# Reordering the drain of a retention layer in the first two stages of a fused two-layer network kernel

**Trace summary.** How to read it: one execution, slowest core, us unless ns; L and a number is a source line. 1 busy time by engine, 2 the same in 40 slices (tenths; PEclk the granted TensorE clock), 3 DMA queues, 4 the chain that set the end, 5 groups by cost and what they waited for, 6 DMA issues and landing times. The chain is left out here.

```text
span 1855.9 us, 70687 instructions
## 1 busy us (share of the span) xinstructions
PE 1766.4 (95%) x30348; PEld 1139.0 (61%) x30348; DVE 1461.7 (79%) x1677; ACT 1161.2 (63%) x2031; POOL 1186.8 (64%) x1285
## 2 busy tenths in 40 slices
PE   7988999999999999999999999999999999998788
PEld 6855665566566566566566556656656656655456
DVE  6488788788877878887878878888887887886385
ACT  4356667666765765765766766666576676675454
POOL 1069677687677777767767767777776776774000
PEclk9899999999999999999999999999999999999899
DMA  4023222323222323223323223223223232222021
GB/s 148 1 55 79 56 68 66 96 64 79 66 68 69 90 69 81 62 55 90 79 64 80 64 63 98 68 66 80 71 56 91 70 78 67 66 65 74 1 63 53
DMA packets 87669, 128.94 MB, mean 69 GB/s; under 512 B 26776, under 2 KB 32800, under 8 KB 87360
## 3 DMA queue, kind: packets, MB, share of 16 engines
q1 hardware_dynamic: 87360, 124.43, 25.8%
HBM read 25.70 MB, written 1.11 MB: 14 GB/s over the span
## 5 line engine op out<-in xcount | busy, mean ns | idle before, releaser
L486 POOL TENSOR_TENSOR lent<-t,lent 128x1024 f32<-128x1024 f32 x192 | 455.4, 2372 | 386.4 <-DVE lent L950 386.4
L477 POOL TENSOR_TENSOR lent<-lent,rn 128x512 f32<-128x512 f32 x384 | 396.4, 1064 | 13.8
L617 PEld LDWEIGHTS sc_ps<-shared,v_win 64*64 64x64 f32 x12288 | 199.2, 136 | 147.1 <-issue 146.1
L788 ACT ACTIVATE sq<-qk_ps 128x1024 f32<-128x1024 f32 x192 | 196.2, 1022 | 94.8 <-PE qk_ps L554 94.1
L569 PEld LDWEIGHTS ring<-ident,lent 128*128 128x128 f32 x1536 | 176.9, 141 | 117.9 <-issue 79.5
L569 PE MATMUL ring<-ident,lent 128*128 128x128 f32 x1536 | 242.6, 281 | 4.4 <-POOL lent L477 3.6
L494 POOL TENSOR_TENSOR shared<-shared,rden 128x512 f32<-128x512 f32 x192 | 196.5, 1045 | 76.6 <-DVE rden L934 76.6
L781 ACT COPY shared<-ring 128x512 f32<-128x512 f32 x192 | 111.2, 579 | 201.2 <-PE ring L601 200.7
L950 DVE TENSOR_TENSOR lent<-qk_ps,rot 128x1024 f32<-128x1024 f32 x192 | 232.5, 1211 | 0.0
L960 DVE TENSOR_REDUCE sums<-sq 128x16 f32<-128x1024 f32 x192 | 231.8, 1208 | 0.0
L946 DVE TENSOR_TENSOR t<-qk_ps,rot 128x1024 f32<-128x1024 f32 x192 | 229.3, 1194 | 2.5 <-ACT sq L788 2.2
(11 more groups left out here) (209 smaller groups left out, 2742.1 us busy)
## 6 DMA issues: line engine op xcount, KB each, us to landing
v_win<-v_tok SPq DMA_DIRECT2D x1488, 64.0 KB
wqkv<-in_w_qkv SPq DMA_DIRECT2D x18, 512.0 KB, 3.6
spread<-gate_rows SPq DMA_DIRECT2D x32, 128.0 KB, 3.4
wo<-in_w_o SPq DMA_DIRECT2D x6, 512.0 KB, 4.0
w<-in_w SPq DMA_DIRECT2D x6, 341.0 KB, 3.2
w<-in_w SPq DMA_DIRECT2D x6, 192.0 KB, 3.0
r_xtok<-in_x SPq DMA_DIRECT2D x4, 256.0 KB, 4.0
out_x<-xo SPq DMA_DIRECT2D x4, 256.0 KB, 2.3
```

The lines of the kernel that those rows point to most:

```text
L477: nc.gpsimd.tensor_tensor(by_head(quarter(qkn, f)), by_head(quarter(qkn, f)), rn[:, 8 * f:8 * (f + 1)].unsqueeze(2).to_broadcast([P, 8, DH ...
L486: nc.gpsimd.tensor_tensor(half(qkn, k), half(t1, k), half(t2, k), ALU.add).then_inc((q_added, k_added)[k], 1)
L617: ins = nc.tensor.matmul(sc_ps[64 * par:64 * (par + 1), part, P * pair + WIN * q:P * pair + WIN * (q + 1)], v_win[64 * part:64 * (part + 1 ...
```

**Old kernel.**

| Measure | Before |
|---|---|
| Device time, median of three | 1851.52 us |
| Profiled execution, its own time | 1857.78 us |
| Span of its profile | 1855.9 us |
| TensorE busy | 1766.4 us (95%) |
| VectorE busy | 1461.7 us (79%) |
| GpSimd busy | 1186.8 us (64%) |
| ScalarE busy | 1161.2 us (63%) |
| Mean granted TensorE clock | 0.985 |
| Mean of one 128x1024 square, ScalarE L788 | 1.022 us |
| Mean of one transpose, TensorE L569 | 0.281 us (four to a bank, overlapping) |

**Task.**

```python
# x: (4, 512, 128)
xn = _layernorm(x)
s = _L0_attn_ref(xn, ...)        # retention: q, k, v, g products, chunked scan, then:
    o = o * lax.rsqrt((o ** 2).mean(-1, keepdims=True) + EPS) * g_norm_w
    o = o * (g * jax.nn.sigmoid(g))
    out = o.reshape(B, T, 2 * D) @ Wo
    return x + out
g = _silu(_L0_ffn_ref(xn, ...))  # six times:
    def attn_layer(x, Wqkv, qs, ksc, Wo):
        q, k, v = jnp.split(x @ Wqkv, 3, -1)         # 16 heads of 64
        q = l2norm(q) * qs
        k = l2norm(k) * ksc
        q = q * cos * scale + rotate_half(q) * sin * scale
        k = k * cos * inv + rotate_half(k) * sin * inv
        out = local_attention(q, k, v)               # windows of 32, and the one before
        return out @ Wo
    x = attn_layer(shift_tokens(x), ...) + x
    x = ffn_layer(shift_tokens(x), ...) + x
x = x + s * g
# layer 1: the same form, with a causal attention and a mixture of 8 experts
```

**Modification.** In stage 0, VectorE takes the last retention norm and `add_out(1)` right behind the rotation of k, and sums the squares of q behind q's rotation, as in all other stages; GpSimd adds q's terms ahead of the inverse norms there too. In stage 1, TensorE does `turn_out(3)` and `out_product(3)` directly behind `out_product(2)`, ScalarE does `copy_out(2)` behind the squares of k and `copy_out(3)` behind `copy_v(1, 0)`, and VectorE does `add_out(2)` behind the rotation of k. No instruction is added or taken away.

```diff
@@ GpSimd
                 if tile_there(g):
-                    if g > 0:
-                        add_terms(g, 0)
+                    add_terms(g, 0)
                     inverse_norms(g)
                     scale_qk(g, 3)
                     scale_qk(g, 2)
-                    if g == 0:
-                        add_terms(g, 0)
@@ TensorE
                 if g == 1:
                     tail.out_product(pe, 2)
+                    tail.turn_out(pe, 3)
+                    tail.out_product(pe, 3)
                 if tile_there(g - 1):
                     transpose_qk(g - 1, 3)
...
                 if up is not None:
                     ffn_up(up, 0)
-                if g == 1:
-                    tail.turn_out(pe, 3)
                 if tile_there(g):
                     project_q(g, 0)
-                if g == 1:
-                    tail.out_product(pe, 3)
@@ ScalarE
-                if g == 1:
-                    tail.copy_out(act, 2)
                 if tile_there(g):
                     squares(g, 1)
                     if g == 0:
                         tail.inverse_norms(act, 3, 2 * TILES + 3)
                         tail.copy_out(act, 1)
+                    if g == 1:
+                        tail.copy_out(act, 2)
                     copy_v(g, 0)
+                    if g == 1:
+                        tail.copy_out(act, 3)
                 if tile_there(g - 1):
                     copy_qkT(g - 1, 3)
...
                 if tile_there(g - 1):
                     copy_qkT(g - 1, 2)
-                if g == 1:
-                    tail.copy_out(act, 3)
@@ VectorE
+                if tile_there(g):
+                    rotate(g, 1)
+                if g == 0:
+                    tail.scaled(dve, 3)
+                    tail.add_out(dve, 1)
                 if g == 1:
                     tail.add_out(dve, 2)
-                if tile_there(g):
-                    rotate(g, 1)
...
                 if tile_there(g):
-                    if g == 0:
-                        sum_squares(g, 0)
-                        tail.add_out(dve, 1)
                     rotate(g, 0)
-                    if g == 0:
-                        tail.scaled(dve, 3)
-                    if g > 0:
-                        sum_squares(g, 0)
+                    sum_squares(g, 0)
```

**Predicted.** It took TensorE, busy 95% of the span, as the bound: 7.4 us at tile 1's q rotation (5.2 of it at retention tile 2's product) plus 1.8 of clock made 9.2, or 1860.7; predicted 1860.5, 8 in 10 between 1853.5 and 1867.

**Outcome.** Run time went up by 0.56%.

The kernel with the change took 1861.28 us (median of six, 1858.6 to 1867.91) beside 1852.05 us for the kernel before (median of six): 9.2 us more. The ratio of the fast runs is 1.0056, 95% interval 1.0039 to 1.0074, which makes the loss 10.4 us and not less than 7.2; all 21 executions on record of the kernel with the change have a median of 1863.09 us. The number of instructions is the same, 70687, and so are the engines' busy times to within 2 us. The loss is waiting, and it lies where the diff acts.

A forecast was written before the change was run, and what follows sets the result against it.

The forecast's parts named there:

- A late start is passed on in full: Tile 1 onward: with TensorE busy 95% of the span, a late start of the second tile is not made up.
- ScalarE waits for the late q sum: Stage 0: both sums at about 112.0 us instead of 106.35, retention tile 2's product at 115.3 instead of 110.08, plus 5.2.
- the retention norm on VectorE: Stage 0: the norm of the last retention tile, put at 1.98 us, comes ahead of the q sum.
- The steps that were interleaved become one chain on TensorE: From 115.3 to 123.0 us on TensorE; tile 1's q rotation at about 126.7 instead of 119.32, plus 7.4 in all.
- The clock: TensorE's longer idle gap should slow the product behind it by about 1.8 us.
- a way to a slower time: Clock low through both output products and the transposes, 4.5 us in place of 1.8, for 1864 us; slower had 0.47.
- Nothing behind it shrinks: Behind tile 1's q rotation no time is won back from its 7.4 us delay.
- the first term: Stage 0: TensorE's product of retention tile 2 starts 5.2 us late.
- the third: TensorE's low clock in the product behind the longer gap, about 1.8 us.
- GpSimd's late scaling of k: Tile 0's k, scaled later on GpSimd, is not last: done by 119.5 us.

**Why the prediction was right, and which of its terms were wrong.**

The main cause, shown: the reordering makes TensorE wait in the first two stages, and the pipeline, which TensorE bounds, is filled 10.2 us later. TensorE's output product of retention tile 2 starts 4.2 us late, because ScalarE's copy for it stands behind a wait for a sum that VectorE now forms later. The steps of retention tile 3, put directly behind that product, add 2.2 us. TensorE's clock, at 1.2 in place of 2.4 GHz behind the idle gaps, adds 4.6 us, and 0.9 us is won back behind that. The measured loss is 9.2 us (1852.05 to 1861.28 us), so the later tiles make little or nothing of it good. The prediction said 1860.5 us by the same mechanism. Its terms went like this; delays are counted from the start of stage 0.

1. *A late start is passed on in full.* Right. VectorE's softmax reciprocal of tile 0 is 10.2 us late, that of the tenth tile 10.3 and that of the fiftieth 9.6. Behind that this one pair of traces comes closer in steps of up to 3 us, down to 5.8 at the last tile, at least one of them a gap and a low clock of the trace before alone; the medians, 9.2 us apart, say that about all of the delay reaches the end.

2. *ScalarE waits for the late q sum, and the copy for retention tile 2 behind it comes late, so TensorE's product starts 5.2 us late.* Right in mechanism, over by 1.0 us: the product starts at 114.28 us in place of 110.08, 4.2 us late. With stage 0's reordering alone it was 3.3 us late; the other 0.9 us are the squares of k, which stage 1's reordering puts ahead of the copy. With stage 1's reordering alone the product was not late at all. The mis-sized term is the retention norm on VectorE, taken from the trace before at 1.98 us. There it had been slowed; in its new place it took 1.21 us, which is 0.8 of the 1.0 us. The rest lies in handovers between instructions. The norm took 1.98 us again with stage 1's reordering alone, where it stands in its old place, and 1.22 us in the two other runs with the new place. In the trace before, it started at 109.98 us while GpSimd was at its scaling (from 108.83 for 2.05 us), and GpSimd's addition behind it took 3.35 us:

```profile
108.83 2.05 POOL L477 TENSOR_TENSOR lent<-lent,rn 128x512 f32<-128x512 f32 x2
110.84 3.35 POOL L486 TENSOR_TENSOR lent<-t,lent 128x1024 f32<-128x1024 f32 x1
```

After, the norm starts first, at 103.99 us, and GpSimd's addition of k's terms pays, beside 2.34 us for the same addition of q's terms:

```profile
104.16 3.27 POOL L486 TENSOR_TENSOR lent<-t,lent 128x1024 f32<-128x1024 f32 x1 [72.46 <-DVE lent L945]
110.24 2.34 POOL L486 TENSOR_TENSOR lent<-t,lent 128x1024 f32<-128x1024 f32 x1 [2.81 <-DVE lent L945]
```

The Trainium skill, "SBUF — State Buffer", section "Who interferes with whom", says that a VectorE instruction with two SBUF inputs contends with a GpSimd instruction that reads SBUF, that the shared ports are an exclusive lock, and that the order of issue decides which of the two waits. The traces agree: 1.21 and 3.27 us where VectorE was first, 1.98 us where GpSimd was.

3. *The steps that were interleaved become one chain on TensorE, 2.2 us more.* Right. With TensorE's gaps filled by products that nothing reads, so that its clock stayed full, VectorE's q rotation of tile 1 was 6.4 us late and the product of retention tile 2 was 4.2, which leaves 2.2 us to the chain.

4. *The clock: 1.8 us, for the one product behind the long gap.* Too small, and the prediction's largest error. The low clock cost 4.6 us of the q rotation's 11.1, since with the gaps filled that delay was 6.4. It slowed both output products (3.57 and 3.75 us, where they took 1.95 before), tile 0's first transposes behind them (1.06 in place of 0.60) and the first q product (1.86 in place of 1.02). The forecast let the clock fall once, and it fell twice. Between the two products TensorE idled for 1.59 and 1.19 us; the clock was back at 1.00 in the first of these waits and in the 1.06 us of transposes behind it, fell again in the second wait, and was at 0.50 for the whole second product. The prediction had a way to a slower time, at 1864 us, with 4.5 us of clock in place of 1.8. That is near in size, but its course was another one, a clock that stays low through both products and the transposes between them. The Trainium skill, "TensorE: Matmul & The Clock Gate", section "Part 1: The HAM clock gate", describes the low clock as the default state and activity as what releases it. The traces agree in kind: with the change the clock was at 0.50 behind the second wait and at 1.00 again from 127.8 us on, in unbroken work, and when the gaps were filled it was at 1.00 throughout.

5. *Nothing behind it shrinks.* Wrong by 0.9 us. From tile 1's q rotation to tile 0's reciprocal the kernel before took 12.8 us (119.32 to 132.16), the changed one 12.0 (130.35 to 142.33). The kernel before had its own gap and clock loss there, a q product of 1.49 us and one of 1.87:

```profile
126.89 0.66 PE L569 MATMUL ring<-ident,lent 128*128 128x128 f32 x4 [2.12 <-POOL lent L477]
127.38 1.49 PE L544 MATMUL qk_ps<-wqkv,state 128*128 128x512 f32 x2
128.67 1.06 PE L569 MATMUL ring<-ident,lent 128*128 128x128 f32 x4
129.52 1.87 PE L544 MATMUL qk_ps<-wqkv,state 128*128 128x512 f32 x2
```

After, the gap at that place is 1.28 us, both q products take 1.02 and both groups of transposes 0.60 to 0.66. The reciprocal waits for an exponential that stands on ScalarE behind the copy of the second transposes, so the first q product (0.5 us shorter) and those transposes (0.5 us shorter) are the 0.9 us.

So the forecast sum, 5.2 + 2.2 + 1.8 = 9.2 us, and the traced one, 4.2 + 2.2 + 4.6 - 0.9 = 10.1 us, are near each other partly because the first term was too large and the third too small. That the forecast sum and the difference of the medians are both 9.2 us is luck.

Both halves of the change do harm. Beside 1852.21 us for the kernel before, the kernel took 1858.02 us with stage 0's reordering alone, and tile 0's reciprocal was 4.0 us late; with stage 1's alone it took 1857.22 us, and the reciprocal was 6.1 us late. What the clock costs is shown in the trace up to the q rotation and for the tiles behind it; in the kernel's whole time the run with filled gaps, 1860.4 us, does not show the gain beyond its noise. GpSimd's late scaling of k is no part of the loss: it ends at 118.3 us (started at 114.28, 4.04 us), and TensorE takes it up at 125.24 only.

**What to carry to other kernels.**

Each engine here takes its instructions in the order written, so an instruction moved back delays also what stands behind its waiter, though it needs nothing of it: here a sum moved on VectorE held up a copy on ScalarE and by it a product on TensorE. Steps of a dependent chain are better interleaved with other work than put side by side: with other work between them the same product took 1.95 us behind a wait of 0.33, put side by side it took 3.75 us behind one of 1.19, at the low clock. In the filling of this pipeline, which one engine bounds, the 10.2 us lost at the first tile were not regained (9.2 us in the medians of the whole time), so such a reordering is priced by following the chain to the first point where the traces run in parallel again, not by counting instructions.

**What the runs showed of the hardware.**

- The same idle time does not always cost the clock. A gap of 2.12 us in the kernel before (ahead of 126.89 us) was followed by a granted clock of 0.70 and 0.50 over the next 4 us, while with stage 0's reordering alone a gap of 2.13 us at the same place was followed by q products of 1.02 us, at a clock of 1.00:

```profile
135.39 0.66 PE L566 MATMUL ring<-ident,lent 128*128 128x128 f32 x4 [2.13 <-POOL lent L477]
135.88 1.02 PE L541 MATMUL qk_ps<-wqkv,state 128*128 128x512 f32 x2
```

- With stage 0's reordering alone the clock was still 0.98 over the 4.8 us gap ahead of the product of retention tile 2, and 0.52 in that product; with the whole change it was down to 0.58 in the gap already. The product took the same either way, 3.54 and 3.57 us.
- The part ahead of stage 0 is the same in all these kernels, and yet stage 0 started at 97.6, 97.6, 99.5, 101.2 and 102.6 us of the span. A shift of a few microseconds has to be counted from the start of the stage, not of the span.
